# The transpose of the normalized input moved behind the second value projection in a two-block transformer kernel

## The diff under test

On TensorE, in each step of all four attention stages, the transpose of the normalized input of sequence b+4 (with its waits) stands behind the second value projection instead of ahead of it. Nothing else differs.

```diff
                         project_v(b, slot, 0, pair)
+                    if now:
+                        project_v(b, slot, 1, pair)
                     if fed:
                         if late:
                             pe.wait_ge(o_out[1], count(*late, 1, 1))
                         else:
                             wait(pe, parts_ready, fed[1] + fed[0]["kfirst"])
                         turn(*fed, par, 7)
-                    if now:
-                        project_v(b, slot, 1, pair)
                     if late:
                         project_out(*late)
```

## The program it belongs to

```python
def _L0_xcond_ref(x, t, context, ...):
    h = _ada_ln(x, t, n1_w, n1_b)
    x = _attn(h, h, q1, k1, v1, o1_w, o1_b, H) + x
    h = _ada_ln(x, t, n2_w, n2_b)
    x = _attn(h, context, q2, k2, v2, o2_w, o2_b, H) + x
    h = _ada_ln(x, t, n3_w, n3_b)
    x = _ff(h, ff_w1, ff_b1, ff_w2, ff_b2) + x      # gated gelu
    return x

def _attn(x, ctx, Wq, Wk, Wv, Wo, bo, heads):
    q, k, v = heads_of(x @ Wq), heads_of(ctx @ Wk), heads_of(ctx @ Wv)
    sim = jnp.einsum('bihd,bjhd->bhij', q, k) * scale
    attn = jax.nn.softmax(sim, axis=-1)
    out = jnp.einsum('bhij,bjhd->bihd', attn, v).reshape(b, n, -1)
    return out @ Wo + bo
# second block: the same order, rope(q), rope(k) in both attentions,
# _ln(context) ahead of the cross-attention, an ungated gelu MLP
```

## Baseline

| | |
|---|---|
| median of 3 runs | 3418.23 us (3415.54 to 3418.31) |
| the profiled execution | 3418.43 us, span 3416.6 us |
| TensorE (PE) busy | 3329.8 us, 97% |
| VectorE (DVE) busy | 2725.6 us, 80% |
| ScalarE (ACT) busy | 2628.7 us, 77% |
| GpSimd (POOL) busy | 1999.6 us, 59% |
| mean granted TensorE clock | 0.991 |
| share of PE in the chain that ended last | 90% |

### One profiled run, no edit

One profiled execution on the slowest core, in us unless ns is written; L12 is line 12 of the kernel. 1 busy time (PEld: TensorE's weight loads), 2 busy tenths in 40 slices (PEclk: granted clock), 3 DMA queues, 4 the chain that ended last, 5 costly groups with the idle time before them and its releaser, 6 DMA issues.

```text
span 3416.6 us, 125264 instructions
## 1 busy us (share of the span) xinstructions
PE 3329.8 (97%) x43541; PEld 3065.6 (90%) x43541; DVE 2725.6 (80%) x7970; ACT 2628.7 (77%) x10961; POOL 1999.6 (59%) x2057
## 2 busy tenths in 40 slices
PE   7999999989999999979989999999999999999989
PEld 6999999989999999969979999999989999999889
DVE  6888888878888888869978888888888888888732
ACT  5777777767777777755558888888888888888867
POOL 3545454534434343433378888888877777777722
PEclk9999999999999999999999999999999999999999
DMA  6000000000000000000000000000000000000001
GB/s 151 1 0 0 0 0 0 0 19 2 0 0 0 0 0 0 1 25 1 0 19 1 0 0 0 0 0 0 2 2 1 0 0 0 0 0 0 2 17 34
DMA packets 33004, 23.69 MB, mean 7 GB/s; under 512 B 13087, under 2 KB 29407, under 8 KB 32863
## 3 DMA queue, kind: packets, MB, share of 16 engines
q1 hardware_dynamic: 32863, 21.81, 2.6%
HBM read 17.61 MB, written 4.19 MB: 6 GB/s over the span
## 4 chain that ended last, share of the span: by engine, by line
PE 90%; DVE 4%; issue 2%; ACT 2%; POOL 1%; DVEq 1%; SPq 0%; DMA 0%; ACTq 0%; POOLq 0%
PE bank L1069 14%; PE bank L1103 14%; PE bank L1114 13%; PE bank L1017 13%; PE bank L1018 10%; PE bank L1019 10%; PE bank L1089 9%; PE bank L1170 2%; PE bank L1178 2%; PE bank L1010 1%; ACT probs L557 1%; DVE kT L962 1%; DVE xn L766 0%; DVE x_all L774 0%; PE bank L1012 0%
## 5 line engine op out<-in xcount | busy, mean ns | idle before, releaser
L417 POOL TENSOR_TENSOR probs<-probs,inv_sum 128x1024 f32<-128x1024 f32 (+1 forms) x512 | 943.5, 1843 | 967.3 <-DVE inv_sum L799 967.3
L557 ACT ACTIVATE probs<-bank,neg_max 128x128 f32<-128x128 f32 (+1 forms) x4096 | 1425.9, 381 | 11.6 <-DVE neg_max L791 11.6
L557 ACT ACTIVATION_READ_ACCUMULATOR probs<-bank,neg_max 128x1 f32 x4096 | 924.0, 226 | 0.0
L791 DVE TENSOR_REDUCE neg_max<-bank 128x4 f32<-128x512 f32 (+1 forms) x1024 | 676.0, 661 | 66.6 <-PE bank L1069 66.2
L1114 PEld LDWEIGHTS bank<-w_o,oT 128*128 128x128 f32 x4096 | 504.6, 194 | 33.0 <-DVE oT L863 5.9
L1069 PE MATMUL bank<-kT,qT 32*128 32x128 f32 (+3 forms) x12288 | 520.5, 276 | 1.2 <-ACT probs L557 1.2
L1114 PE MATMUL bank<-w_o,oT 128*128 128x128 f32 x4096 | 507.3, 278 | 6.8 <-DVE oT L863 4.5
L1069 PEld LDWEIGHTS bank<-kT,qT 32*128 32x128 f32 (+1 forms) x12288 | 479.7, 187 | 10.1 <-issue 1.4
L430 POOL TENSOR_TENSOR qT<-times_cos,times_sin 128x512 f32<-128x512 f32 x256 | 323.7, 1284 | 139.8 <-DVE times_sin L842 139.8
L566 ACT ACTIVATE probsT_upper<-bank 128x512 f32<-128x512 f32 (+1 forms) x256 | 153.3, 599 | 289.7 <-PE bank L1089 289.7
L1089 PE MATMUL bank<-ident,probs 64*128 64x64 f32 (+1 forms) x8192 | 350.1, 225 | 9.0 <-POOL probs L417 3.9
(11 more groups left out here) (121 smaller groups left out, 7312.1 us busy)
## 6 DMA issues: line engine op xcount, KB each, us to landing
out<-x_all SPq DMA_DIRECT2D x64, 64.0 KB, 1.6
ctx_all<-in_ctx SPq DMA_DIRECT2D x1, 2880.0 KB, 34.0
times_cos<-in_L_xcond_q SPq DMA_DIRECT2D x2, 512.0 KB, 6.9
w_o<-in_L_xcond_o_w SPq DMA_DIRECT2D x2, 512.0 KB, 13.6
w<-in_L_xcond_ff_w SPq DMA_DIRECT2D x3, 256.0 KB, 3.1
x_all<-in_x SPq DMA_DIRECT2D x1, 512.0 KB, 4.3
times_sin<-in_L_xcond_k SPq DMA_DIRECT2D x1, 512.0 KB, 5.6
probsT_upper<-in_L_xcond_v SPq DMA_DIRECT2D x1, 512.0 KB, 6.6
```

The lines of the kernel that those rows point to most:

```text
L417: pool.tensor_tensor(pg, pg, r, ALU.mult).then_inc(p_ready, 1)
L557: last = act.activation(probs[:, g, i, 0:nk], bank[g][:, i * nk:(i + 1) * nk], ACT.Exp, bias=neg_max[:, par, at:at + 1], accum_out=row_sum ...
L791: dve.tensor_reduce(neg_max[:, par, HG * g:HG * g + HG], bank[g][:, 0:HG * gst["nk"]].rearrange("p (h j) -> p h j", h=HG), AX_X, ALU.max, ...
```

## Measured

The kernel now needs 1.0% more time.

The kernel with the change took 3453.34 us (median of 4 runs, 3451.48 to 3454.95), the kernel before, measured beside it, 3418.19 us. The ratio is 1.0105, with a 95% interval from 1.0087 to 1.0122: 35 us more, where 22 us were forecast.

The account below looks back on a forecast made before the run. TensorE, busy 97% of the span, was taken to bound the attention stages. New waits of 25 us in the plain stages, a little taken off for stage borders and adapting slack, gave 3440 us, range 3418 to 3451.

Parts of the forecast that it names:

- TensorE's own work is as long in either order: In the attention stages, no instruction is added or removed; the transpose costs one slot, about 0.11 us, in either place.
- The rival forecast: In all 256 steps, two uninterrupted value projections save the 0.11 us switch: 3390 us; chance of faster 0.08.
- The transpose and ScalarE's chain are 0.70 us later: In plain self-attention the transpose moves from 606.89 to about 607.59 us; ScalarE's modulation and eight exponentials start 0.70 us later.
- The rotary stages lose nothing: In rotary stages the modulation stands behind four exponentials, over 1 us after even the moved transpose's end; nothing is lost.
- The slack in plain self-attention: From GpSimd's second scaling to TensorE's second turn: 0.53 us slack, release about 0.08 us, 0.25 us new wait a step.
- The wait in plain cross-attention, 0.14 us: In plain cross-attention, scaling ends at 1211.08 us, load at 1211.72 us: slack 0.64 us, new wait 0.14 us a step.
- The sum: Over 64 steps in each plain stage: 64 x 0.25 + 64 x 0.14 = 25 us of added wait.

## Afterwards

### Why the prediction had the right side and a third too little

**The main cause.** The step of TensorE got longer because, in the two plain attention stages, ScalarE's eight exponentials stand in its order behind the modulation of the transposed input. The transpose lands 0.70 us later, ScalarE idles 1.49 us instead of 0.76 us, and everything behind the exponentials is about that much later, up to the second turn of the probabilities on TensorE, which had only 0.27 us of slack in plain self-attention and about 0.5 us in plain cross-attention. The steps grew by 0.435 us and 0.20 us. The Trainium skill says in "PSUM — Partial Sum Buffer" (Engine vs sequencer instructions) that the queues of ScalarE, VectorE and GpSimd are strict FIFO. The trace agrees: ScalarE sat idle 1.49 us ahead of the modulation with the exponentials behind it waiting. A run shows it: with four of the eight exponentials put ahead of the modulation, and the transpose left in its new place, the kernel took 3419.05 us, ratio 0.9995 (0.9986 to 1.0005) to the kernel before.

**TensorE's own work is as long in either order: right.** From the first value product to the output projection it takes 1.63 us before (606.07 to 607.70 us) and after (604.84 to 606.47 us). With the move in the plain stages only, the kernel took 3452.3 us, so nearly the whole loss is there; with the move in all four stages, rotary steps grew by 0.01 us at most. The rival forecast, 3390 us by two uninterrupted value projections that save 0.11 us a step, fell with this.

**The transpose and ScalarE's chain are 0.70 us later: right.** The slot of 0.11 us was divided out of 1.95 us for 16 products, which gives 0.12 us; the starts of the transpose and the output projection after it are 0.11 us apart (606.36 and 606.47 us). TensorE's stretch from the transpose to the second turn shrank from 6.40 us (606.89 to 613.29 us) to 5.70 us, as the profile with the exponentials moved shows, while the chain through ScalarE kept its length: VectorE's second reciprocal starts 3.69 us after the transpose before (606.89 to 610.58 us) and 3.73 us after (606.36 to 610.09 us).

**The rotary stages lose nothing: right.** Their modulation stands behind four exponentials already, and their steps are 11.766 and 11.877 us after, 11.756 and 11.868 us before.

**The slack in plain self-attention, 0.53 us between the end of GpSimd's second scaling and TensorE's second turn, less a release of 0.08 us, so a wait of 0.25 us: this step failed.** It looked only at GpSimd's scaling. That branch alone costs 0.31 us: with VectorE's copy put ahead of its statistics, the load comes 0.11 us after the scaling and 6.01 us after the transpose (median of 42 steps), against 5.70 us of TensorE's own work. Another branch behind the exponentials was tighter: VectorE's reciprocal waits for them, and behind it in VectorE's order stand two sets of statistics and then a copy of turned probabilities out of PSUM, which TensorE's turn also waits for. Before the change this copy reads

```profile
612.02 0.68 DVE L805 COPY probsT<-bank 128x512 f32<-128x512 f32 x1
```

so it ended at 612.70 us, and TensorE starts 0.32 us after the end of such a copy (612.22 to 612.54 us after the change), as a register instruction and a semaphore instruction of TensorE still stand between. That is 613.02 us, 0.27 us ahead of the load at 613.29 us. 0.70 - 0.27 = 0.43 us; the step grew by 0.435 us. In 32 of 43 steps of the kernel after it is this copy that released the load last, and in the other 11 the scaling, with nearly the same length of step. Two runs show that the copy's branch is real. With the scaling cut by half, which leaves four heads undivided by their sums, plain cross-attention fell back to 11.461 us but plain self-attention only to 11.799 us (3435.4 us in all). With the scaling cut and the statistics also moved ahead of the reciprocal, self-attention fell to 11.440 us and the kernel to 3419.0 us. Relieving VectorE's branch alone did not help: with only the copy put ahead of the statistics the kernel stayed at 3453.9 us, as the scaling held the turn and the copy of kT, now later, held TensorE another 0.19 us; with only the statistics put ahead of the reciprocal it took 3462.2 us, as the scaling then started later.

**The wait in plain cross-attention, 0.14 us: right mechanism, too small.** Here GpSimd's scaling is the last to release the turn. The slack was 0.64 us as read, the release, taken as 0.08 us, was 0.11 us; 0.70 + 0.11 - 0.64 = 0.17 us, measured 0.20 us a step.

**The sum.** 64 x 0.25 + 64 x 0.14 = 25 us should have been 64 x 0.435 + 64 x 0.20 = 41 us. The first steps of the stages and the borders change that, and 35 us are left. The forecast took 3 us off its sum for borders and adapting slack and so came to 3440 us with a range that ended at 3451 us, 2 us below the measured 3453.34 us. In the profiles, the stretch from the first to the last transpose of a stage grew by 26.8 us in plain self-attention, by 10.4 us in plain cross-attention and by 2.0 us in the two rotary stages together. The border into the gated MLP got 3.1 us longer, that from the last rotary stage into the last MLP 4.1 us shorter (73.7 to 69.6 us). With the move in the plain stages only it is 73.7 us again, so that gain goes with the move in the rotary stages; why, was not tried.

### What to carry to other kernels

When an instruction is made later on a full engine, look up what stands behind its consumer in the consumer's own order, not only who needs its result: here the consumer's result was in good time, and the innocent exponentials behind it cost 1%. Then follow every branch from there back to the full engine, also work that needs none of the late data but stands in an in-order queue behind work that does; the slack is that of the tightest branch, and with two branches nearly even, shortening one can show little or nothing. Count in it what the full engine itself still has to issue between the last release and the delayed instruction: here a register instruction and a semaphore instruction stood in the 0.32 us between the copy's end and the load, and where they did not the load came 0.07 us after the copy. Filling the consumer's idle time with independent work ahead of it can undo the harm, as four exponentials did here.

### What the runs showed of the hardware

- TensorE's weight load started 0.11 to 0.12 us after the recorded end of GpSimd's scaling, the last thing it waited for, in most steps (1220.10 to 1220.21 us, 623.23 to 623.35 us), and 0.22 us after it in 11 of 43 steps of plain self-attention with VectorE's statistics put ahead of its reciprocal (640.53 to 640.75 us).
- It started 0.32 us after the recorded end of VectorE's copy from PSUM (612.22 to 612.54 us, 620.10 to 620.42 us), but 0.07 us after it (348.67 to 348.74 us) in 11 of 43 steps of plain self-attention with the scaling cut by half. In the slow steps TensorE's sequencer has a register instruction and a semaphore instruction between the copy's end and the load; in the fast ones its last semaphore instruction, 0.69 us long, spans the copy's end. So of two releasers that end within 0.05 us of each other by the record, the one that looks earlier can be the later, by what TensorE still issues behind the wait for it. That this is the whole difference was not tested.
- A transpose of 128 x 128 costs one slot of 0.11 us on TensorE, whether it stands between two fp32r projections or between one and the output projection, which is not split into high and low parts: 1.63 us for the stretch from the first value product to the output projection in both orders.
